# Both halves of the shifted read issued ahead of both halves of the raw write, in an attention and feed-forward kernel

**Profile.** The page is one execution under the profiler, slowest core; times in us unless marked ns, Lnnn a source line. Parts: engine busy times, 40 slices in busy tenths (PEclk is TensorE's granted clock), DMA queues, the critical chain, the costliest instruction groups (busy, mean ns, idle before and its releaser), DMA issues.

```text
span 982.4 us, 15786 instructions
## 1 busy us (share of the span) xinstructions
PE 824.5 (84%) x4844; PEld 525.4 (53%) x4844; DVE 728.8 (74%) x2101; ACT 656.7 (67%) x1167; POOL 131.5 (13%) x355
## 2 busy tenths in 40 slices
PE   2479878988889988988888988888899888899867
PEld 0255555555565555655555555655556555556525
DVE  5267666977877878787868779787878778678854
ACT  3357666776866777666866678577777767656553
POOL 5101000230121101230112101220102301101000
PEclk9979999999999999999999999999999999999998
DMA  6799999999998999899998999899998999999600
GB/s 126 248 383 356 373 360 372 356 339 366 362 375 316 334 375 372 311 347 369 357 342 284 345 391 370 307 332 370 374 364 296 353 367 327 364 311 334 243 0 22
DMA packets 107459, 316.63 MB, mean 322 GB/s; under 512 B 17776, under 2 KB 19440, under 8 KB 107376
## 3 DMA queue, kind: packets, MB, share of 16 engines
q1 hardware_dynamic: 104400, 314.96, 91.4%
q10 hardware_dynamic: 2976, 0.66, 0.3%
HBM read 165.88 MB, written 149.68 MB: 321 GB/s over the span
## 4 chain that ended last, share of the span: by engine, by line
PE 42%; DMA 13%; DVE 12%; ACT 10%; SPq 4%; issue 4%; POOL 1%; DVEq 0%; ACTq 0%
PE act_ps L1134 12%; DMA q_rows<-q_split 12%; PE pv_ps L1152 7%; PE ac_ps L1118 7%; PE act_ps L1106 6%; ACT raw L603 4%; PE aux_ps L1037 3%; DVE score L814 3%; ACT prob_t L611 2%; PE aux_ps L1025 2%; DVE stats L721 2%; DVE score L804 2%; SPq L415 1%; ACT hid L640 1%; PE aux_ps L1051 1%
## 5 line engine op out<-in xcount | busy, mean ns | idle before, releaser
L611 ACT ACTIVATE prob_t<-act_ps 128x512 f32<-128x512 f32 x512 | 286.2, 606 | 145.5 <-PE act_ps L1134 138.7
L603 ACT ACTIVATE raw<-act_ps 128x512 f32<-128x512 f32 x512 | 270.4, 607 | 134.7 <-PE act_ps L1106 132.4
L804 DVE CUSTOM_DVE_ANT_0 score<-ac_ps,score 128x512 f32<-128x512 f32 x512 | 340.1, 682 | 11.1 <-DMA score<-raw 11.1
L814 DVE TENSOR_SCALAR score<-score,row_max 128x512 f32<-128x512 f32 x512 | 247.7, 502 | 127.8 <-PE ac_ps L1118 82.7
L1134 PE MATMUL act_ps<-ident,score 128*128 128x128 f32 x2048 | 297.9, 279 | 40.9 <-DVE score L814 35.4
L1134 PEld LDWEIGHTS act_ps<-ident,score 128*128 128x128 f32 x2048 | 241.9, 143 | 145.5 <-issue 71.3
L1118 PE MATMUL ac_ps<-k_rows,q_rows 128*128 128x512 f32 x512 | 239.8, 494 | 20.1 <-DVE row_max L804 18.3
L1106 PE MATMUL act_ps<-pos_rows,q_rows 128*128 128x512 f32 x512 | 165.4, 428 | 47.0 <-DMA q_rows<-q_split 46.6
L1106 PEld LDWEIGHTS act_ps<-pos_rows,q_rows 128*128 128x128 f32 x512 | 92.3, 195 | 125.7 <-DMA q_rows<-q_split 56.7
L1152 PE MATMUL pv_ps<-prob_t,v_cols 128*32 128x512 f32 x1024 | 139.3, 618 | 3.9 <-ACT prob_t L611 3.9
L1118 PEld LDWEIGHTS ac_ps<-k_rows,q_rows 128*128 128x128 f32 x512 | 94.7, 193 | 58.6 <-DVE row_max L804 44.8
(11 more groups left out here) (117 smaller groups left out, 553.9 us busy)
## 6 DMA issues: line engine op xcount, KB each, us to landing
raw<-raw SPq DMA_DIRECT2D x256, 513.0 KB, 6.6
score<-raw SPq DMA_DIRECT2D x256, 512.0 KB, 7.3
q_rows<-q_split SPq DMA_DIRECT2D x128, 128.0 KB, 6.8
q_split<-split SPq DMA_DIRECT2D x32, 256.0 KB, 4.9
k_rows<-k_split SPq DMA_DIRECT2D x256, 32.0 KB, 6.0
k_split<-split SPq DMA_DIRECT2D x16, 256.0 KB, 5.3
x_prep<-L_attn_x SPq DMA_DIRECT2D x9, 256.0 KB, 5.7
x_post<-L_attn_x SPq DMA_DIRECT2D x7, 256.0 KB, 5.5
```

The costliest lines, as they stand in the source:

```text
L603: nc.scalar.activation(raw[:, k % 2, it, 1:ROW], act_ps[it][:], ACT.Copy).then_inc(raw_copied, 1)
L611: nc.scalar.activation(prob_t[:, prob_slot((k - LAG_EXP) % H), jt, :], act_ps[jt][:], ACT.Exp, scale=SCALE).then_inc(exp_done, 1)
L804: nc.vector.tensor_tensor_reduce(out=s, in0=ac_ps[it % 2][:], in1=s, scale=1.0, scalar=LOWEST, op0=ALU.add, op1=ALU.max, accum_out=row_max ...
L814: nc.vector.tensor_scalar(s, s, row_max[:, c:c + 1], None, ALU.subtract).then_inc(shifted_max, 1)
```

**Old kernel.**

- measured time before: 989.0 us (986.62 to 989.45)
- profiled execution, own time: 984.15 us
- its span in the profile: 982.4 us
- TensorE (PE) busy: 824.5 us, 84%
- VectorE (DVE) busy: 728.8 us, 74%
- ScalarE (ACT) busy: 656.7 us, 67%
- share of the DMA engines taken by the queue of SyncE: 91.4%
- moved by DMA: 316.63 MB, mean 322 GB/s
- chain that ended last, largest shares by engine: PE 42%, DMA 13%, DVE 12%, ACT 10%, SyncE's queue 4%
- of it, transfer of the query rows: 12%

**Computes.**

```python
def _relative_shift(emb):
    b, h, l1, l2 = emb.shape
    padded = jnp.concatenate([jnp.zeros((b, h, l1, 1), emb.dtype), emb], axis=-1)
    padded = padded.reshape(b, h, l2 + 1, l1)
    return padded[:, :, 1:, :].reshape(b, h, l1, l2)

# attention, per batch b and head h
AC = jnp.einsum('bihd,bjhd->bhij', q + u, k)
BD = _relative_shift(jnp.einsum('bihd,jhd->bhij', q + v, p))
attn = jax.nn.softmax((AC + BD) / math.sqrt(d), axis=-1)
out = jnp.einsum('bhij,bjhd->bihd', attn, val).reshape(b, s, d) @ Wf + bf
# then x = x + out, and
h = layernorm(gelu(einsum('btd,hd->bth', layernorm(x), ternary(W_fc))))
x = x + einsum('bth,dh->btd', h, ternary(W_proj))
```

**Change tried.** In the step of SyncE's program, a loop over the two halves issued write half 0, read half 0, write half 1, read half 1. Now both halves of the read (of unit m = k - 2) are issued first, behind the same two waits, and then both halves of the write (of unit k), behind theirs. The loads of the query and key rows come after, as before. Transfers, sizes, buffers and waits are the same.

```diff
-                    for t in range(0, T, 2):
-                        if n is not None:
-                            slot = k % RING
-                            if t == 0 and n >= RING:
-                                sp.wait_ge(shifted_read[slot], (turn(b, k, 0) + 1) * 32 - 32)
+                    if m is not None:
+                        slot = (k - LAG_READ) % RING
+                        sp.wait_ge(raw_written[slot], turn(b, k, LAG_READ) * 32 + 32)
+                        if m >= RING:
+                            sp.wait_ge(turned, (m - (RING - 1)) * T)
+                        for t in range(0, T, 2):
+                            sp.dma_start(score[:, slot, t:t + 2, :],
+                                         raw_dram[slot][S:S + S * S].rearrange("(p t m) -> p t m", p=P, m=S)[:, t:t + 2, :]
+                                         ).then_inc(shifted_read[slot], 16)
+                    if n is not None:
+                        slot = k % RING
+                        if n >= RING:
+                            sp.wait_ge(shifted_read[slot], (turn(b, k, 0) + 1) * 32 - 32)
+                        for t in range(0, T, 2):
                             sp.wait_ge(raw_copied, n * T + (t + 2))
                             sp.dma_start(raw_dram[slot].rearrange("(p t m) -> p t m", p=P, m=ROW)[:, t:t + 2, :],
                                          raw[:, k % 2, t:t + 2, :]).then_inc(raw_written[slot], 16)
-                        if m is not None:
-                            slot = (k - LAG_READ) % RING
-                            if t == 0:
-                                sp.wait_ge(raw_written[slot], turn(b, k, LAG_READ) * 32 + 32)
-                                if m >= RING:
-                                    sp.wait_ge(turned, (m - (RING - 1)) * T)
-                            sp.dma_start(score[:, slot, t:t + 2, :],
-                                         raw_dram[slot][S:S + S * S].rearrange("(p t m) -> p t m", p=P, m=S)[:, t:t + 2, :]
-                                         ).then_inc(shifted_read[slot], 16)
```

**Estimate beforehand.** TensorE and, in quick steps, the one DMA queue were taken to bound the steps in turn. Recovering half the query-row stall (-23 us) less 8 us for later writes gave -15 us: 974 us, range 958 to 991.

**After the run.** Change in run time: +0.8%.

The changed kernel takes 995.8 us (median of 8 runs, 993.7 to 1000.3) against 989.2 us (median of 8 runs, 983.0 to 991.0) for the kernel before. The ratio is 1.008 with a 95% interval of 1.0051 to 1.0109: slower by 0.8%, where 974 us was forecast. The profiled execution took 996.24 us, with a span of 994.4 us.

What follows compares the result with a forecast made beforehand.

Steps and rivals of the forecast that it cites:

- nothing is added: On the DMA queue: bytes ahead of the query rows stay the same, moved sooner where it had a gap; no size given.
- The filling of gaps: On SyncE's queue: a read's 1.02 MB goes out during the wait for ScalarE's copies, taking 2.8 us at 362 GB/s.
- The stall for query rows: At TensorE: 46.6 us in 27 waits for query rows, half counted as recovered, -23 us.
- The slower way that was named: Head of SyncE's program: reads wait for late writes, holding writes and query rows; +15 us, 1004 us; slower had chance 0.20.
- quick steps: Steps where SyncE has no wait and the DMA queue's bytes bound the time; only the order changes there.

**Why the prediction was wrong.**

**What happened.** The changed kernel takes 995.8 instead of 989.2 us because the full DMA queue, which is the limit here, moves the same bytes more slowly when two halves of a read stand next to each other and then two halves of a write. The packets of SyncE's queue took 923 us instead of 898 us for the same 314.96 MB. The order is the cause: with two kernels in which no read depends on a write, the grouped order took 1004.0 us and the alternating one 981.6 us, with 41 us more packet time. Reads with no write beside them filled 19.5% of the time from 60 to 890 us instead of 14.0% and are slower than the mix of both, but by the estimate below they are the smaller part of the loss; the larger part lies where both run together with query, key or split rows in flight.

**The step that failed.** The prediction said that the bytes ahead of the query rows stay the same and nothing is added, and so priced the change by when transfers start, at one rate of 362 GB/s. Bytes were kept, but not the time for them: the order also changes the rate at which the queue moves them. That term stood at zero in the sum. Its size is the difference between alternating halves and grouped ones, both with the read first: 995.8 - 977.3 = 18.5 us, or 1.008 - 0.9845 = 2.35% of the kernel before, 23 us.

**The filling of gaps was right in its direction; that its size came near the forecast is in part luck.** The forecast was a net gain of 15 us from reads that go out while SyncE waits for ScalarE's copies. In the changed kernel the share of time with no packet in flight did fall, from 1.5% to 0.2%. With the reads moved ahead but the halves left alternating, the kernel took 977.3 us, 0.9845 of before in the same comparison (0.9769 to 0.9921), or 14 us less than the 991.1 us of before there. But not by the terms of the sum: TensorE's wait for query rows fell by 11 us there, not 23, and the time with no packet in flight from 1.5% to 0.6% of 830 us, some 7 us; reads and writes side by side also ran faster, at 389 instead of 380 GB/s. The change gained this and lost it again, with 6.6 us on top, in the second thing it did: putting the two reads, and the two writes, next to each other. (A small slip of the sum: the read of a unit is 256 packets of 4096 bytes, 1.05 MB, so 2.9 us at 362 GB/s and not 2.8.)

**The stall for query rows grew.** The forecast counted half of it as recovered, 23 us. TensorE's wait for the rows went from 46.6 to 55.9 us, since they land after 7.8 instead of 6.8 us. With the reads ahead and the halves alternating it was 35.9 us, a gain of 10.7 us and about half of what was counted.

**The slower way that was named is real but not the cause.** It was that late writes would hold the next read at the head of SyncE's program, for 1004 us. Writes do land later (8.4 against 6.6 us), and SyncE waits 40.1 us for them. But such a wait does not cost time as long as the DMA engines have work, and no packet was in flight for only 0.2% of the time. With that dependence removed, the grouped order was still 22.4 us over the alternating one. ScalarE's wait for a free raw buffer does not explain it either: 6.3 us in the changed kernel, 7.7 us with alternating halves.

**Where the rate was lost.** An estimate from the packets takes each kind of stretch between 60 and 890 us and asks how much time it would have saved at 395 GB/s, the rate of reads and writes together in the changed kernel when no query, key or split rows are in flight. In all, that is 104 us in the changed kernel and 78 us with alternating halves, read first, where the spans of the two traces differ by 29 us. Reads alone have 46 of it against 39: they are more frequent in the changed kernel (19.5% against 12.3%), but less slow (284 against 244 GB/s). Reads and writes together with rows in flight have 41 against 18 (329 against 362 GB/s). The pair in which no read depends on a write shows the same: 45 against 41 for reads alone, 44 against 17 for the mix with rows. So the lone reads explain some 4 to 7 us and the mix with rows 22 to 27, of which the faster mix without rows gives 7 to 11 back. In the packets it shows as a tail: 339 raw writes took over 400 ns in the changed kernel, 43 with alternating halves and 33 before. That the order lowers the rate is shown; why it does so in these stretches is not.

**Before, the queue was closer to its limit than the waits told.** The prediction took TensorE as the limit of most steps, with 46.6 us of waits for query rows, and the queue as that of quick steps only. But there was no packet in flight on any of the 16 engines for only 1.5% of the time from 60 to 890 us, so there was little more than 12 us of such gaps to fill, and little room to hide a loss of rate.

**What to carry to other kernels.**

On a queue that is full, the order of transfers is a price of its own. Here alternating the halves of reads and writes of DRAM, read first, was the fastest order (977.3 us), and each order with both halves of one direction together was slower than the kernel before (995.8 to 1036.0 us). A change that both moves transfers earlier and regroups them should be split and timed in two; here the first was worth 1.5% and the second took more than that back. And compare the packet time of a queue (its share times the span) for equal bytes before and after: if it grows, the loss is in the rate, whatever the waits say.

**What the runs showed of the hardware.**

With no query, key or split rows in flight, large reads of DRAM with no raw write beside them ran at 206 to 308 GB/s over whole traces, and both together at 380 to 396 GB/s in all but one order (325 with the writes first and grouped). With such rows in flight both together ran at 277 to 365 GB/s. The slower packets are a tail and not all of them: a packet of a shifted read had a median of 159 ns before and after the change, but a mean of 188 ns before and 196 ns in the changed kernel, and 1315 instead of 1133 of the 32,768 took over 400 ns. Of as many packets of raw writes, 339 instead of 33 did. What makes this tail was not tested.
